# A fused convolution-attention and mixture-of-experts kernel: new orders in its opening, its transition between the stages, and its end

**Profiler page.** One profiled execution on the slowest core, in us unless ns is written; L12 is line 12 of the kernel. 1 busy time (PEld: TensorE's weight loads), 2 busy tenths in 40 slices (PEclk: granted clock), 3 DMA queues, 4 the chain that ended last, 5 costly groups with the idle time before them and its releaser, 6 DMA issues.

```text
span 412.9 us, 6491 instructions
## 1 busy us (share of the span) xinstructions
PE 370.7 (90%) x1888; PEld 298.0 (72%) x1888; DVE 209.3 (51%) x654; ACT 128.8 (31%) x390; POOL 275.0 (67%) x304
## 2 busy tenths in 40 slices
PE   0799999899899888899999999999999999999920
PEld 0689999799799665567777777777777767777720
DVE  5598687987997816323333333333333323333364
ACT  2144133233223345233333333333333333333200
POOL 5988798778774200467877778777777778887410
PEclk9999999999999957899999999999999999999985
DMA  7999996001001001159999999999999995555579
GB/s 268 390 366 330 276 280 196 1 0 65 1 2 66 1 0 64 54 140 296 259 249 241 259 274 255 266 245 264 267 249 223 267 230 93 98 86 70 110 230 332
DMA packets 45361, 75.96 MB, mean 184 GB/s; under 512 B 4912, under 2 KB 27952, under 8 KB 45200
## 3 DMA queue, kind: packets, MB, share of 16 engines
q1 hardware_dynamic: 33040, 56.68, 43.2%
q0 software_dynamic: 12288, 18.88, 24.5%
HBM read 57.81 MB, written 17.73 MB: 183 GB/s over the span
## 4 chain that ended last, share of the span: by engine, by line
PE 74%; DVE 10%; DMA 8%; issue 2%; POOL 2%; ACT 1%; SPq 0%; POOLq 0%; DVEq 0%; ACTq 0%
PE bank L950 25%; PE bank L973 18%; PE bank L873 6%; DMA routed_sum<-prod,slot_token 5%; PE bank L960 4%; PE bank L858 4%; PE bank L859 4%; PE bank L860 4%; PE bank L983 3%; DVE rank_hot L535 2%; DVE prod L432 2%; PE bank L907 2%; DMA kv<-routed_sum 2%; DVE st L411 1%; PE bank L931 1%
## 5 line engine op out<-in xcount | busy, mean ns | idle before, releaser
L388 POOL DMA_INDIRECT routed_sum<-prod,slot_token x64 | 101.4, 1585 | 36.6 <-issue 15.5
L378 POOL DMA_INDIRECT qT<-token_rows,slot_token x64 | 67.9, 1060 | 38.5 <-DVE slot_token L666 19.3
L950 PE MATMUL bank<-w_sb,xn 128*128 128x352 f32 x256 | 86.5, 460 | 1.3 <-DVE he L561 0.8
L561 DVE TENSOR_TENSOR he<-ge,bank 128x176 f32<-128x176 f32 x93 | 31.4, 337 | 102.6 <-ACT ge L759 102.6
L759 ACT ACTIVATE ge<-bank 128x176 f32<-128x176 f32 x93 | 29.5, 317 | 148.0 <-PE bank L950 148.0
L328 POOL TENSOR_TENSOR kv<-kT 128x256 f32<-128x256 f32 (+1 forms) x128 | 64.7, 534 | 10.9 <-PE bank L860 10.7
L973 PE MATMUL bank<-wb_sb,xn 96*128 96x256 f32 x256 | 65.9, 379 | 0.0
L950 PEld LDWEIGHTS bank<-w_sb,xn 128*128 128x128 f32 x256 | 48.3, 190 | 18.9 <-issue 2.0
L432 DVE TENSOR_TENSOR prod<-bank,qT 128x128 f32<-128x128 f32 (+1 forms) x192 | 50.6, 323 | 13.5 <-PE bank L860 13.4
L572 DVE TENSOR_SCALAR prod<-bank,qT 128x256 f32<-128x256 f32 x64 | 31.0, 484 | 35.2 <-PE bank L973 31.5
L973 PEld LDWEIGHTS bank<-wb_sb,xn 96*128 96x128 f32 x256 | 43.5, 190 | 3.5
(11 more groups left out here) (102 smaller groups left out, 449.6 us busy)
## 6 DMA issues: line engine op xcount, KB each, us to landing
w_sb<-in_wa SPq DMA_DIRECT2D x64, 352.0 KB, 5.1
wb_sb<-in_wb SPq DMA_DIRECT2D x64, 192.0 KB, 5.2
routed_sum<-blank SPq DMA_DIRECT2D x2, 2176.0 KB, 20.7
token_rows<-rows SPq DMA_DIRECT2D x16, 160.0 KB, 1.9
T<-in_taps SPq DMA_DIRECT2D x4, 512.0 KB, 7.2
T<-routed_sum SPq DMA_DIRECT2D x4, 512.0 KB, 4.9
X<-in_x SPq DMA_DIRECT2D x1, 1536.0 KB, 12.4
kT<-in_ctx SPq DMA_DIRECT2D x1, 1536.0 KB, 15.5
```

The source lines that it names most:

```text
L378: pool.indirect_dma_start(out=xe[:, s, :], out_offset=None, in_=xf_dram, in_offset=bass.IndirectOffsetOnAxis(ap=slot_token[:, e:e + 1], ax ...
L388: pool.indirect_dma_start(out=acc_dram[i], out_offset=bass.IndirectOffsetOnAxis(ap=slot_token[:, e:e + 1], axis=0), in_=ye[:, e % YE_R, :] ...
L950: last = pe.matmul(HH[i % 2][:, 0:2 * FI], lhsT=xeT[:, e % 2, k, :] if routed else xfT(e // 2, k), rhs=w_sb[:, e % WR, k * 2 * FI:(k + 1) ...
```

**Old kernel.**

| what | before |
|---|---|
| time, median of 3 (range) | 416.21 us (414.82 to 416.88) |
| profiled execution: its time, its span | 415.03 us, 412.9 us |
| busy: TensorE, VectorE, ScalarE, GpSimd | 370.7, 209.3, 128.8, 275.0 us |
| TensorE busy in 20 to 40 / 141 to 148 / 157 to 168 us | 19.29 / 4.27 / 9.28 us |
| granted TensorE clock in 141 to 148 / 148 to 157 / 157 to 168 us | 0.88 / 0.50 / 0.81 |
| one shared FFN item near the end, start to start | 2.27 us |
| one gather, one scatter-add on GpSimd (idle before each, at 339 to 372 us) | 1.06, 1.59 (0.30) us |
| last matmul ends, last store is issued | 395.25, 408.44 us |

**Reference program.**

```python
# x: 16 x 128 x 256, ctx: 16 x 128 x 256, all float32
def xattn(k, v, q, ssm_kernel, D, head_dim):      # k = v = ctx, q = layernorm(x)
    kv = einsum('bhil,bhjl->bijhl', k_, v_)       # 16 heads, head_dim 8
    y = irfft(rfft(kv, n=512) * rfft(ssm_kernel, n=512))[..., :256]   # causal convolution over l
    out = y + kv * D
    return einsum('bijhl,bhil->bjhl', out, q_)
x = x + xattn(...)
xf = layernorm(x).reshape(2048, 256)
scores = softmax(xf @ gate_w.T)                   # 64 experts
gate_vals, idx = top_k(scores, 6)                 # capacity 128 tokens per expert, in token order
routed = sum over the chosen experts of gate * (silu(xe @ w1.T) * (xe @ w3.T)) @ w2.T    # inner 176
shared = (silu(xf @ sw1.T) * (xf @ sw3.T)) @ sw2.T                                       # inner 352
out = x + routed + shared
```

**Modification.** The opening: the diagonal `dtap` is formed head by head on ScalarE in place of one VectorE operation; the first convolution precedes the transposes of q; GpSimd forms only one constant (`rank_no`) before its first products and the others at heads 17 and 20; the first statistics, scales, norms and q of groups 1 to 3 are at later heads. The transition: the last chunk is halved by VectorE and then summed by pairs of tiles, in two banks; the second norm, logits and softmax of the last group go by pairs; the logits of the last group have banks of their own; all orders are new, and the slot numbers are computed before items 3 and 4. The end: F_LAST is 8 in place of 5, so eight shared items lie behind the experts; three first sums and one second sum of quarters are made on GpSimd behind its scatter-adds, and the quarters are stored in the order 0, 2, 1, 3.

```diff
+STATS_AT = (3, 4, 8, 9, 17, 18)
+SCALE_AT = (9, 14, 23)
+NORM_AT = (12, 21)
+Q_AT = (11, 15, 23)
-F_LAST = 5
+F_LAST = 8
+OUT_ORDER = (0, 2, 1, 3)
...
+        OL = (bank[3][:, 0:P], bank[6][:, 0:P])
...
+        def logit(g, j):
+            if g < GROUPS - 1:
+                return bank[6][:, j * E:(j + 1) * E]
+            return TR[j // 2][:, (j % 2) * E:(j % 2 + 1) * E]
...
-            for g in range(GROUPS):
-                sp.wait_ge(sum1, g + 1)
+            for g in OUT_ORDER:
+                sp.wait_ge(whole_sum[g], 1)
                 sp.dma_start(out..., A0(g)).then_inc(s_out, 16)
...  GpSimd
+            numbers(rank_no, 1, 0)
             scale1(0)
             for n in range(NH):
                 products(n)
-                if n == 0:
+                if n == H + 1:
                     more_constants()
+                if n == H + 4:
+                    numbers(expert_no, -1, E)
...
-                if n in (8, 9, 10):
-                    scale1(n - 7)
+                if n in SCALE_AT:
+                    scale1(SCALE_AT.index(n) + 1)
...
-            scale2(GROUPS - 1)
+            scale2(GROUPS - 1, B - GB, B - 2)
+            scale2(GROUPS, B - 2, B)
...
             pool.sem_inc(last_add, 1)
+            pool.wait_ge(ye_ready, len(ITEMS) - F_LAST)
+            for g in range(GROUPS - 1):
+                pool.wait_ge(a_in[1][g], 16)
+                pool.tensor_tensor(A1(g), A1(g), X[:, g * GB:(g + 1) * GB, :], ALU.add).then_inc(half_sum[g], 1)
+            pool.wait_ge(a_in[0][1], 16)
+            pool.wait_ge(half_sum[1], 1)
+            pool.tensor_tensor(A0(1), A0(1), A1(1), ALU.add).then_inc(whole_sum[1], 1)
...  VectorE
-            dve.tensor_tensor(dtap, anti[:, :].unsqueeze(1).to_broadcast([P, H, P]),
-                              dsk[:, :].unsqueeze(2).to_broadcast([P, H, P]), ALU.mult).then_inc(s_dmul, 1)
-            dve.wait_ge(s_dmul, 1)
+            dve.tensor_tensor(nmr1[:, 0:GB], nm1[:, 0:GB], rs1[:, 0:GB], ALU.mult).then_inc(ln1_scale, 1)
+            add_diagonal(0)
+            add_diagonal(1)
+            add_diagonal(2)
...
+                if n == NH - 2:
+                    fold_last(slice(0, CH - 1), NH - 1)
+                if n == NH - 1:
+                    fold_last(slice(CH - 1, CH), NH)
...
             gated_first(0)
-            onehots(t - 3)
             for j in range(GB):
                 x2(t + j)
                 stats2(t + j)
-            moments2(g)
+                if j % 2:
+                    moments2(t + j - 1, t + j + 1)
             gated_first(1)
+            onehots(t - 3)
             onehots(t - 2)
+            largest(g, (0,))
             finish(0)
+            largest(g, (1,))
             onehots(t - 1)
+            best(g)
+            choose(g)
             gated_first(2)
             finish(1)
-            largest(g)
-            best(g)
-            choose(g)
-            hidden(3)
-            finish(2)
             keys_of(g)
             decode(g)
...
             dve.scalar_tensor_tensor(slot_token[:, :], TABLE, -1.0, empty, ALU.add, ALU.add).then_inc(slot_step, 1)
+            hidden(3)
+            finish(2)
+            hidden(4)
+            finish(3)
...
+            whole(0)
             finish(len(ITEMS) - 1)
+            whole(2)
             dve.wait_ge(ye_ready, len(ITEMS))
-            for g in range(GROUPS):
-                dve.wait_ge(a_in[1][g], 16)
-                dve.tensor_tensor(A1(g), A1(g), X[:, g * GB:(g + 1) * GB, :], ALU.add).then_inc(sum0, 1)
-            for g in range(GROUPS):
-                dve.wait_ge(a_in[0][g], 16)
-                dve.wait_ge(sum0, g + 1)
-                dve.tensor_tensor(A0(g), A0(g), A1(g), ALU.add).then_inc(sum1, 1)
+            dve.wait_ge(a_in[1][GROUPS - 1], 16)
+            dve.tensor_tensor(A1(GROUPS - 1), A1(GROUPS - 1), X[:, B - GB:B, :], ALU.add
+                              ).then_inc(half_sum[GROUPS - 1], 1)
+            whole(GROUPS - 1)
...  ScalarE
+            for h in range(H // 2):
+                diagonal(h)
             norm1(0)
+            for h in range(H // 2, H):
+                diagonal(h)
             evac_q(0)
...  TensorE
-            transpose_q(0)
             for n in range(NH):
                 conv(n)
-                if n in (7, 11, 14):
-                    transpose_q((n - 4) // 3)
+                if n == 0:
+                    transpose_q(0)
+                if n in Q_AT:
+                    transpose_q(Q_AT.index(n) + 1)
...
             up(0)
-            sum_over_i(CHUNKS - 1)
+            last_sum(0)
+            last_sum(1)
+            transpose_o_pair(g, 0)
+            transpose_o_pair(g, 1)
+            up(1)
+            hidden_in(0)
+            up(2)
+            down(0)
             table(t - 4)
-            hidden_in(0)
-            transpose_o(g)
-            up(1)
-            down(0)
+            transpose_xf(g, 0)
+            logits(g, 0)
+            transpose_xf(g, 1)
             table(t - 3)
-            up(2)
+            logits(g, 1)
             hidden_in(1)
-            transpose_xf(g, 0)
-            transpose_xf(g, 1)
             table(t - 2)
             down(1)
+            up(3)
+            ranks(g)
+            hidden_in(2)
             table(t - 1)
-            logits(g)
-            hidden_in(2)
             down(2)
-            up(3)
             up(4)
-            ranks(g)
-            hidden_in(3)
-            down(3)
             table(t)
             table(t + 1)
             table(t + 2)
             table(t + 3)
+            hidden_in(3)
+            down(3)
             up(5)
             hidden_in(4)
             down(4)
```

More of the change, by code:

```diff
@@ L209, in build @@
             "he_transposed", "heT_ready")]
-        down_done, ye_ready, sum0, sum1 = [sem(n) for n in ("down_done", "ye_ready", "sum0", "sum1")]
+        down_done, ye_ready = sem("down_done"), sem("ye_ready")
+        half_sum, whole_sum = [[sem(f"{n}{g}") for g in range(GROUPS)] for n in ("half_sum", "whole_sum")]
         def sum_of(e):
@@ L300, in _, with numbers @@
                                base=0, pattern=[[-1, P]], channel_multiplier=1).then_inc(s_setup, 1)
+            def numbers(to, step, first):
+                pool.iota(to[:, :, :], pattern=[[step, to.shape[1]], [0, TOPK]], base=first, channel_multiplier=0,
+                          allow_small_or_imprecise_dtypes=True).then_inc(s_setup, 1)
             def more_constants():
@@ L446, in stats2, with moments2 @@
                 dve.bn_stats(st2[:, t, :], X[:, t, :]).then_inc(ln2_stat, 1)
-            def moments2(g):
-                for t in range(GB * g, GB * g + GB):
+            def moments2(a, b):
+                for t in range(a, b):
                     dve.wait_ge(ln2_stat, t + 1)
                     dve.bn_aggr(mv2[:, t, :], st2[:, t, :]).then_inc(ln2_aggr, 1)
-                tiles = slice(GB * g, GB * g + GB)
-                dve.wait_ge(ln2_aggr, GB * g + GB)
+                tiles = slice(a, b)
+                dve.wait_ge(ln2_aggr, b)
@@ L469, in best, with largest @@
-            def best(g):
-                dve.wait_ge(ex_ready, GB * g + GB)
+            def largest(g, pairs=(0, 1)):
+                for pair in pairs:
+                    dve.wait_ge(logit_done, 2 * g + pair + 1 if g == GROUPS - 1 else 2 * g + 2)
+                    if g:
+                        dve.wait_ge(negm_ready, 2 * g - 1)
+                    for j in (2 * pair, 2 * pair + 1):
+                        last = dve.max(top[:, j, :], logit(g, j))
+                    last.then_inc(top_done, 1)
+                for pair in pairs:
+                    dve.wait_ge(top_done, 2 * g + pair + 1)
+                    if g:
+                        dve.wait_ge(ex_ready, GB * g)
+                    dve.tensor_scalar(negm[:, 2 * pair:2 * pair + 2], top[:, 2 * pair:2 * pair + 2, 0], -1.0, None,
+                                      ALU.mult).then_inc(negm_ready, 1)
@@ L471, in best @@
+            def best(g):
+                for j in range(GB):
+                    dve.wait_ge(ex_ready, GB * g + j + 1)
+                    if g and j == 0:
+                        dve.wait_ge(replaced, g)
+                    last = dve.max(top8[:, j, :], ex[:, j, :])
+                last.then_inc(best_done, 1)
                 if g:
                     dve.wait_ge(score_ready, GB * g)
-                    dve.wait_ge(replaced, g)
                 dve.reciprocal(rsum[:, :], exsum[:, :]).then_inc(rsum_ready, 1)
-                for j in range(GB):
-                    last = dve.max(top8[:, j, :], ex[:, j, :])
@@ L499, in keys_of @@
                                   ).then_inc(z_ready, 1)
-                dve.tensor_tensor(base[:, :], M[:, GB - 1, :], RANK[:, (GB - 1) * E:GB * E], ALU.add
-                                  ).then_inc(base_ready, 1)
+                if g < GROUPS - 1:
+                    dve.tensor_tensor(base[:, :], M[:, GB - 1, :], RANK[:, (GB - 1) * E:GB * E], ALU.add
```

(113 more changed lines are left out.)

87 lines of the change are left out of this document (43 added, 44 removed).

**Outcome.** The edit saved 1.5% of the run time.

| what | before | after |
|---|---|---|
| time, median | 416.28 us | 409.89 us |
| ratio to before, 95% interval | | 0.9846, [0.9811, 0.9881] |
| profiled execution: its time, its span | 415.03 us, 412.9 us | 410.07 us, 408.0 us |
| busy: TensorE, GpSimd | 370.7, 275.0 us | 366.8, 286.2 us |

What follows compares the result with a forecast made beforehand. TensorE was taken to bound the kernel almost throughout (370.7 of 412.9 us busy). Opening 3.5, transition 6 and end 6 sum to 15.5 us, some of it lost: 416.2 - 15 = 401.5 us, range 395 to 408.

Steps and rivals of the forecast that it cites:

- The opening: Heads 0 and 1: moving GpSimd's constants to heads 17 and 20 and convolving head 0 before the transposes gains 3.5 us.
- The transition: Last sum to first gathered rows, 39.7 us: halved sum, work by pairs beside FFN items and earlier slots gain 6 us.
- The end: Behind the experts: earlier last scatter-add and sums off the path finish the last quarter near 401.5, not 408.4; 6 us.
- Three shared items moved behind the experts: Experts' section: moving three items of 2.27 us each behind it issues the last scatter-add some 6.5 us before 392.91.
- eight buffers absorb the lag of GpSimd: Experts: GpSimd needs 3.25 us per expert, TensorE asks every 3.17; the buffers absorb this lag of 5 us.
- The sums at the end: After the last item: 4.63 us of sums leave the path but for one quarter, part of the end's 6 us.

**Why the prediction was wrong.**

The prediction was 401.5 us, range 395 to 408; measured were 409.89 us. The direction was right, the gain of 6.4 us less than half of the 15 forecast. The main cause: with eight shared items behind the experts in place of five, GpSimd's queue of gathers and scatter-adds, with its stalls, and not TensorE, set the length of the experts' section (from the first to the last expert's result), so the three items taken out of it (6.8 us of TensorE work) did not shorten it (205.7 us in place of 204.7). In the profiled executions the opening gave 3.7 us of the 3.5 forecast, the transition 5.1 of 6, and the end cost 3.9 us where 6 were to be won. Point by point:

*The opening, forecast 3.5 us, because the second convolution had waited for GpSimd's constants: right.* The first FFN matmul of the transition moved from 133.12 to 129.40, 3.7 us. GpSimd's constants no longer stand between the first two heads, and TensorE, busy 95% of 50 to 100 us, kept the gain.

*The transition, forecast 6 us from a shorter last sum, work by pairs and earlier slots: nearly right.* From that matmul to the first matmul of expert 0 it is 36.5 us in place of 41.6, 5.1 us less. The slot numbers come 12.8 us earlier in all, but items 3 to 5, which now stand behind them, let only 8.8 us through. Part of their time ran at half clock, where four matmuls of an item took 2.07 us in place of 1.13, as the windows of the kernel after show (TensorE's busy time stands first behind the length, the granted clock before the last two numbers):

```profile
150.00:157.00 7.00, 5.34 (x34) 3.37 (x32) 4.94 (x17) 2.79 (x6) 0.40 (x1) 0.83 0.01 4
157.00:163.00 6.00, 5.42 (x13) 3.60 (x14) 1.10 (x3) 0.84 (x4) 4.78 (x5) 0.63 0.36 97
```

The granted clock stood at the lower of its two levels (1.2 of 2.4 GHz) from about 154.7 to 161.5 us. The Trainium skill's page "TensorE: Matmul & The Clock Gate", section "Part 1: The HAM clock gate", ties this clock to how busy the array has been. By its busy time this trace doesn't bear that out here: of the 1.66 us that TensorE idled in the first window, 0.4 lie in the 4.5 us before 154.5, and most of the rest behind 155.

*Three shared items moved behind the experts, forecast to bring the last scatter-add 6.5 us forward: this step failed, and it is the main cause of the miss.* I took TensorE for the pace of the experts and wrote that eight buffers absorb the lag of GpSimd, 3.25 us per expert against 3.17. That counted GpSimd's pace without its stalls, and the kernel before showed them already: first scatter-add to last gather, 56 pairs, took 189.1 us there, 3.38 each. Measured from the first to the last expert's result, the section took 204.7 us before and 205.7 us after, with 6.8 us less TensorE work in it; TensorE waited 6.8 us for gathered rows instead. Its own pace would have been 196.9 us, 3.13 per expert. Two experiments show what made the difference, and in each the section came down to that: with the gathers taken off GpSimd (as many rows, at fixed places, loaded by SyncE) the kernel took 397.66 us and the section 196.9; with most of the weight traffic of experts 16 to 63 left out it took 400.39 us and the section again 196.9. In the latter GpSimd issued 56 pairs of scatter-add and gather in 181.5 us, back to back; in the kernel after they took 191.4 us, 9.9 us more, and GpSimd's idle time before scatter-adds was 10.2 us longer, as scatter-adds waited for earlier ones on the same sum to land. That the stalls come from these landings is read from the trace; more than two sums in DRAM, which would loosen that wait, were not tried. The slack was thin: the gather for expert 8 is issued at 175.7 us, behind the first expert's scatter-add, and TensorE takes its rows at 186.2, 10.5 us later. A gather lands after 4.8 us (the median), so 5.7 us are left, enough for 56 x 0.08 = 4.5 us of slower pace, not for 9.9 us of stalls besides: 4.5 + 9.9 - 5.7 = 8.7 us are over, and the section was 8.8 us longer than TensorE's own pace. With less weight traffic the distance of 10.5 us shrank slowly and was 6.4 at the last gather; in the kernel after it was down to 5.2 at expert 25 already.

Because the section did not shrink, the move was a loss. In the kernel before, the items came on top behind it, and the sums behind them: eight items behind the experts in place of five, alone, made 419.87 us out of 416.4, a ratio of 1.0078 [1.0038, 1.0118]. In the kernel after, five again made 407.63 us out of 409.89, though there the intervals overlap: the last expert's result came 1.7 us earlier (376.99), in a section of 203.8 us without a wait for rows, and the last scatter-add landed in 6.3 us in place of 8.0.

*The sums at the end (4.63 us on VectorE), forecast to leave the path and so to help win 6 us: they were not on it.* Before, VectorE had made its four first sums by 395.74 + 4.63 = 400.37, and the first quarter of the second sum landed only at about 402.7; the two times stood in the rows I had read. The path there was the last scatter-add, its landing, 2 MB of loads and 2 MB of stores, with a DMA share of 1.09 from 401 to 408 us. The forecast's own times did not fit its sum either: the last quarter at 401.5 in place of 408.4 is 6.9 us, counted as 6, and it leaves out what the opening and the transition had won by then. With all sums back on VectorE the kernel took 409.68 us, the same as after. From the landing of the last scatter-add to the end of the span it is 14.3 us before and 15.3 after: VectorE's second sum takes 1.97 us beside GpSimd's 2.34 in place of the 1.22 of one alone, and the last quarter's two sums are made last, at 401.44 and 402.76. The Trainium skill's page "GPSIMD Engine Reference", section 1 (Specifications), says that GpSimd's SBUF interfaces are shared with VectorE, with contention where a VectorE instruction has two SBUF inputs; the 1.97 us agree.

*A cost I had not counted: the landing of the last scatter-add.* It took 5.7 us before (392.91 to 398.62) and 8.0 after (384.72 to 392.74). The four loads of the first sum's quarters, 2 MB, are issued from 382.16 on after, two right beside it and two 2.6 us ahead of it; before, two were beside it as well, but the other two 5.0 us ahead. With five items behind the experts the two were 4.3 us ahead, and it took 6.3 us. That the loads are what delays it was read from the traces and not tried by itself. By the Trainium skill's page "DMA: Bandwidth & Descriptors", section "Anatomy of one DMA", a transfer of GpSimd's path takes 2.0 us plus its bytes at 436 GB/s, an estimate of 2.3 us for 128 KB. In the kernel before, the fastest scatter-add landed after 3.8 us (issue included) and the median after 5.4, so an adding scatter into DRAM under traffic is not to be priced so; the measurement decides.

The sum as it came, in the profiled executions: -3.7 (opening), -5.1 (transition), +1.0 (experts), -0.4 (last result to the issue of the last scatter-add), +2.3 (its landing), +1.0 (from there to the end): -4.9 us of span, beside 6.4 us in the medians. The +1.0 of the experts is less than the section varied between traces without a change in it (205.7 and 208.1 us).

**What to carry to other kernels.**

Before work is taken away from the busiest engine in a loop, look at the pace of the second busiest with its waits included: total time of its instructions and of the idle time before them over the loop, not the sum of their durations. Here 3.25 us per pair looked like a match for 3.17; 189 us for 56 pairs (3.38) could be read from the kernel before, and 191 us (3.42) was measured after. At the end of a kernel, find which landing ends the chain before shortening the arithmetic in front of it; arithmetic that was done while a load was under way, as the first four sums here, cost nothing. And a size like the number of items behind a loop should be tried at its old value once the rest of a change is in.

**What the runs showed of the hardware.**

GpSimd needs 1.59 us to issue a scatter-add of 128 rows of 1 KB and 1.06 us for a gather of 128 rows, with 0.30 us before each, and these do not change with the traffic. As many rows loaded by SyncE as plain transfers take nothing of GpSimd's time; that made 12 us of difference. Stalls of scatter-adds for one another depend on the other traffic, as far as these two runs go: at 105 to 123 GB/s there were next to none in 56 pairs, at 187 to 256 GB/s some 10 us. VectorE's add of 128x1024 float32 took 1.97 us where it overlapped an add of the same size on GpSimd (2.34 us), and 1.23 us alone.
